# Layer norm's transposes for part of the tiles moved to DMA, tokens stored by tile, and the first roots placed ahead of the value weights

**Profiler page.** The page is one execution under the profiler, slowest core; times in us unless marked ns, Lnnn a source line. Parts: engine busy times, 40 slices in busy tenths (PEclk is TensorE's granted clock), DMA queues, the critical chain, the costliest instruction groups (busy, mean ns, idle before and its releaser), DMA issues.

```text
span 2404.8 us, 36570 instructions; the slowest of 8 cores (2396.0 to 2404.8 us)
## 1 busy us (share of the span) xinstructions
PE 2345.9 (98%) x11904; PEld 1110.1 (46%) x11904; DVE 1276.1 (53%) x2458; ACT 789.7 (33%) x1648; POOL 193.0 (8%) x313
## 2 busy tenths in 40 slices
PE   3999999999999999999999999999999999999998
PEld 2554555555444444444444444444444444444443
DVE  4521677778334676767665512166666656561212
ACT  2542788888322323232323000013333333310000
POOL 1110000000000100000000011020000000000101
PEclk9999999999999999999999999999999999999999
DMA  7720566794456799999964479795444444446885
GB/s 176 186 68 1 96 136 132 143 183 118 167 163 187 161 180 168 184 175 184 169 127 105 136 171 229 222 175 92 88 88 88 88 88 88 88 131 170 200 229 102
DMA packets 151493, 341.61 MB, mean 142 GB/s; under 512 B 18312, under 2 KB 57864, under 8 KB 147216
## 3 DMA queue, kind: packets, MB, share of 16 engines
q0 software_dynamic: 46272, 155.67, 39.9%
q1 hardware_dynamic: 102928, 179.42, 23.7%
q10 hardware_dynamic: 2112, 4.19, 0.6%
HBM read 396.32 MB, written 78.12 MB: 197 GB/s over the span
## 4 chain that ended last, share of the span: by engine, by line
PE 93%; DMA 3%; DVE 1%; issue 1%; ACT 1%; SPq 0%; POOL 0%; DVEq 0%; POOLq 0%; ACTq 0%
PE pb L654 44%; PE pb L734 21%; PE pb L551 8%; PE pb L535 8%; PE pb L487 3%; PE pb L500 3%; PE pb L573 1%; PE pb L587 1%; PE pb L746 1%; DMA dnsums<-dsum 1%; DMA xb<-xo 1%; DMA wot<-wot 1%; PE pb L473 1%; PE pb L641 0%; PE pb L609 0%
## 5 line engine op out<-in xcount | busy, mean ns | idle before, releaser
L654 PE MATMUL pb<-xh,wraw 128*128 128x512 f16 x2816 | 636.7, 379 | 0.0
L654 PE MATMUL pb<-xh,wsum 128*128 128x512 f16 x2112 | 486.5, 380 | 2.8 <-ACT ev L1290 2.8
L654 PEld LDWEIGHTS pb<-xh,wraw 128*128 128x128 f16 x2816 | 275.6, 98 | 332.3 <-issue 0.6
L654 PEld LDWEIGHTS pb<-xh,wsum 128*128 128x128 f16 x2112 | 206.9, 98 | 253.1 <-issue 4.9
L734 PE MATMUL pb<-dring,h 128*128 128x512 f16 x1408 | 305.9, 379 | 0.0
L535 PE MATMUL pb<-xg,wqb 128*128 128x512 f16 x1024 | 237.6, 379 | 2.8 <-ACT qao L1182 2.8
L551 PE MATMUL pb<-wot,qao 128*128 128x512 f16 x1024 | 227.6, 379 | 2.6 <-DMA wot<-wot 1.4
L734 PEld LDWEIGHTS pb<-dring,h 128*128 128x128 f16 x1408 | 137.7, 98 | 166.2
L734 PE MATMUL pb<-dring,hs 128*128 128x512 f16 x968 | 210.7, 379 | 0.0
L1290 ACT COPY ev<-pb 128x512 f32<-128x512 f32 x88 | 51.5, 585 | 393.0 <-PE pb L654 380.2
L979 DVE TENSOR_TENSOR ev<-ev,ev 128x512 f32<-128x512 f32 x88 | 60.9, 692 | 205.6 <-ACT ev L1302 205.6
(11 more groups left out here) (128 smaller groups left out, 2494.0 us busy)
## 6 DMA issues: line engine op xcount, KB each, us to landing
dring<-dnsums SPq DMA_DIRECT2D x297, 256.0 KB, 4.5
wraw<-gt POOLq DMA_DIRECT2D x44, 1024.0 KB, 9.7
wraw<-ut POOLq DMA_DIRECT2D x44, 1024.0 KB, 9.3
draw<-dnt POOLq DMA_DIRECT2D x44, 512.0 KB, 10.4
dnsums<-dsum SPq DMA_DIRECT2D x44, 512.0 KB, 10.1
dnsums<-draw SPq DMA_DIRECT2D x44, 384.0 KB, 8.4
xb<-xo SPq DMA_DIRECT2D x32, 512.0 KB, 8.6
x1t<-xo SPq DMA_DIRECT2D x16, 1024.0 KB, 7.8
```

The source lines that it names most:

```text
L654: i = pe.matmul(ph(bank), lhsT=w[:, c, :], rhs=x[:, :, c, :], start=(first and c == 0), stop=(c == 7), skip_group_check=True)
```

**Starting point.**

| what | value |
|---|---|
| median of 3 runs | 2408.46 us (2405.75 to 2498.2) |
| profiled execution: time, span of its slowest core | 2406.44 us, 2404.8 us |
| TensorE busy | 2345.9 us, 98% of the span |
| VectorE, ScalarE, GpSimd busy | 1276.1, 789.7, 193.0 us |
| TensorE idle before the first norm's transposes | 37.5 us |
| TensorE idle before the first quartet's fourth phase, until ScalarE's eviction (L1290) | 2.8 us |
| mean of a 512-column matmul: gate and up (L654, tokens by tile), queries (L535, 512 in one run) | 379 ns, 379 ns |
| bytes moved by DMA | 341.61 MB, mean 142 GB/s |

**Computes.**

```python
# per core: 2048 tokens of one sequence, a halo of 256 earlier tokens, 4 sink tokens; D = 2048
x = x + attn(layernorm(x), wq, wk, wv, wo)
x = x + ffn(layernorm(x), gate_w, up_w, down_w, gate_s, up_s, down_s)

def layernorm(x, eps=1e-5):                     # no weight, no bias
    m, v = mean(x, -1), var(x, -1)
    return (x - m) / sqrt(v + eps)

def attn(x, wq, wk, wv, wo):                    # 16 heads of 128, 4 key/value heads
    q, k, v = heads(x @ wq.T), heads(x @ wk.T), heads(x @ wv.T)
    mask = (k_pos <= q_pos) & ((k_pos < 4) | (k_pos >= q_pos - 255))
    return softmax(mask(q @ k.T / sqrt(128))) @ v  ->  @ wo.T

def ffn(x, ...):                                # 5632 inner features, ternary weights
    g, u = (x @ gate_w.T) * gate_s, (x @ up_w.T) * up_s
    return ((silu(g) * u) @ down_w.T) * down_s
```

**Modification.** From the eleventh tile of the order of `TILES` on (`T_DMA = 10`), the first norm's tiles are transposed by two DMA transposes each, issued by SyncE, in place of TensorE's 16 pieces and ScalarE's two copies. `xg` is laid out as four tiles of [feature piece, 128 tokens] in place of [feature piece, 512 tokens]. In the second norm `T_FIRST` goes from 3 to 8, so tiles 3 to 7 go by DMA too. GpSimd issues the value weights' loads ahead of its third root (one load) and its fourth (three), where all four stood ahead of the first root; each waits for a later input tile than before. ScalarE runs a small activation ahead of the first norm. The second norm's last apply moves behind the third eviction of the first quartet.

```diff
--- before.py
+++ after.py
@@ -137,7 +137,7 @@
 
 
     xgh = sb("xgh", 35072, [128, DC, HALO + SINK], F16)
-    xg = [sb(f"xg_{g}", 43392 + 16384 * g, [128, DC, 512], F16) for g in range(4)]
+    xg = [sb(f"xg_{g}", 43392 + 16384 * g, [128, 4, DC, 128], F16) for g in range(4)]
 
     kf = [sb(f"kf_{k}", off, [128, NBT - 1, KT], F16)
           for k, off in enumerate((108928, 113696, 118464, 141664))]
@@ -228,7 +228,7 @@
         return stack.enter_context(nc.semaphore(name))
 
 
-    m_const, m_gu = sem("m_const"), sem("m_gu")
+    m_const, m_gu, m_at = sem("m_const"), sem("m_gu"), [sem(f"m_at{i}") for i in range(2)]
     m_wk, m_wv = [sem(f"m_wk{h}") for h in range(4)], [sem(f"m_wv{i}") for i in range(4)]
     m_idh = sem("m_idh")
     m_x = [sem(f"m_x{i}") for i in range(4)]
@@ -305,6 +305,15 @@
 
     K_ORDER = [k for i in range(NBT) for k in keys_at(i)]
 
+    T_DMA = 10
+
+    def xnst_free(eng, i):
+
+        if i - 2 >= T_DMA:
+            eng.wait_ge(m_at[i % 2], 32 * ((i - 2 - T_DMA) // 2 + 1))
+        elif i >= 2:
+            eng.wait_ge(t_tr, 2 * (i - 1))
+
     def v_bank(i):
         return 4 + i if i in (2, 3) else 2 + i % 2
 
@@ -315,7 +324,7 @@
         if b == LAST:
             return xgh[:, :, HALO:HALO + SINK]
         g, j = divmod(b - 2, 4)
-        return xg[g][:, :, 128 * j:128 * j + 128]
+        return xg[g][:, j, :, :]
 
 
 
@@ -417,7 +426,7 @@
         return sum(x1_buf(k) == x1_buf(t) for k in range(t + 1))
 
 
-    T_FIRST = 3
+    T_FIRST = 8
 
 
     def store(eng, e):
@@ -480,7 +489,10 @@
             b = TILES[i]
             rw = a_rows(b)
             if part[0] == 0:
-                pe.wait_ge(a_tr, 2 * (i + 1))
+                if i < T_DMA:
+                    pe.wait_ge(a_tr, 2 * (i + 1))
+                else:
+                    pe.wait_ge(m_at[i % 2], 32 * ((i - T_DMA) // 2 + 1))
                 if i >= 4:
                     pe.wait_ge(a_v, i - 1)
             for dc in part:
@@ -498,7 +510,8 @@
                 pe.wait_ge(a_k, n - 1)
             for dc in range(DC):
                 k = pe.matmul(ph(4 + n % 2)[:, 0:ng], lhsT=wkt_sb[:, hc, dc, :],
-                              rhs=x[:, dc, :], start=(dc == 0), stop=(dc == DC - 1))
+                              rhs=x[:, dc, :] if G == 0 else x[:, :, dc, :],
+                              start=(dc == 0), stop=(dc == DC - 1))
             k.then_inc(t_k, 1)
 
         for i in range(2):
@@ -516,7 +529,7 @@
                 a_values(i, range(4 * part, 4 * part + 4))
         a_transposes(4)
         for i in range(5, NBT + 1):
-            if i < NBT:
+            if i < T_DMA:
                 a_transposes(i)
             a_values(i - 1)
             for G, hc in keys_at(i - 1):
@@ -532,7 +545,7 @@
                 elif n >= 2:
                     q_ready(pe, n - 2)
             for dc in range(8 * half, 8 * half + 8):
-                k = pe.matmul(ph(q_bank(n)), lhsT=wqb[s][:, dc, :], rhs=xg[g][:, dc, :],
+                k = pe.matmul(ph(q_bank(n)), lhsT=wqb[s][:, dc, :], rhs=xg[g][:, :, dc, :],
                               start=(dc == 0), stop=(dc == DC - 1))
             if half == 1:
                 k.then_inc(t_q, 1)
@@ -811,8 +824,7 @@
             dve.wait_ge(p_r1, i + 1)
             dve.tensor_scalar(nb, mean, rs, -1.0, ALU.mult, ALU.mult).then_inc(v_nb1, 1)
             dve.wait_ge(v_nb1, i + 1)
-            if i >= 2:
-                dve.wait_ge(t_tr, 2 * (i - 1))
+            xnst_free(dve, i)
             dve.tensor_scalar(xnst[i % 2][0:rw, 0:1024], x[0:rw, 0:1024], rs, nb,
                               ALU.mult, ALU.add).then_inc(v_norm, 1)
 
@@ -928,7 +940,6 @@
         def x_sums(sp):
             if sp == 0:
                 dve.wait_ge(m_xnt, 32 * T_FIRST)
-                dve.wait_ge(a_xt, 2 * (8 - T_FIRST))
             else:
 
                 dve.wait_ge(m_xh, 48)
@@ -1127,8 +1138,7 @@
         def ln1_apply(i):
             rw = a_rows(TILES[i])
             act.wait_ge(v_nb1, i + 1)
-            if i >= 2:
-                act.wait_ge(t_tr, 2 * (i - 1))
+            xnst_free(act, i)
             act.activation(xnst[i % 2][0:rw, 1024:2048], xbuf[i % 4][0:rw, 1024:2048], AF.Identity,
                            bias=bag[i % 2][0:rw, 4:5], scale=bag[i % 2][0:rw, 3:4]).then_inc(a_norm, 1)
 
@@ -1159,6 +1169,8 @@
                 act.copy(kf[hc][:, 4 * G - 2:4 * G + 2, 0:128], ph(4 + n % 2).rearrange(
                     "p (t k) -> p t k", t=4)).then_inc(a_k, 1)
 
+        act.wait_ge(m_const, 16)
+        act.activation(stats[:, 20:21], cst_sb[:, 1:2], AF.Identity)
         for i in range(4):
             ln1_apply(i)
             ln1_evacuate(i)
@@ -1265,9 +1277,10 @@
                 act.copy(dest, ph16(6 + hf).rearrange("p (c q) -> p c q", c=8)).then_inc(a_xt, 1)
 
         for t in range(O_IN // 4, NT):
-            ln2_apply(t)
             if t < NT - 1:
-                xt_copies(t)
+                ln2_apply(t)
+                if t >= T_FIRST:
+                    xt_copies(t)
 
         def gu_quartet(sp, q):
             Q, P, m = NQ * sp + q, NPAIR * sp + q // 2, q % 2
@@ -1294,6 +1307,8 @@
             act.copy(ev_p1[m], ph(X)).then_inc(a_sn, 1)
             act.wait_ge(t_ph, 7 * Q + 3)
             act.copy(ev_z5[m], ph(Z)).then_inc(a_sn, 1)
+            if Q == 0:
+                ln2_apply(NT - 1)
             act.wait_ge(t_ph, 7 * Q + 4)
             if Q == NQ:
                 act.wait_ge(m_out[0], 128)
@@ -1334,16 +1349,23 @@
 
     @blk.sync
     def _(sp_):
+        def a_dma_transposes(i):
+            sp_.wait_ge(v_norm, i + 1)
+            sp_.wait_ge(a_norm, i + 1)
+            for hf in range(2):
+                sp_.dma_start_transpose(out=a_dest(TILES[i])[:, 8 * hf:8 * hf + 8, :],
+                                        in_=xnst[i % 2][:, 1024 * hf:1024 * hf + 1024]
+                                        ).then_inc(m_at[i % 2], 16)
+
         for i in range(NBT):
             if i >= 4:
                 sp_.wait_ge(v_norm, i - 3)
                 sp_.wait_ge(a_norm, i - 3)
-            if i == 4:
-
-                sp_.wait_ge(m_wv[2], 16)
-            if i == 5:
-
-                sp_.wait_ge(m_wv[3], 16)
+            if i - 4 >= T_DMA:
+                a_dma_transposes(i - 4)
+            if i in (4, 5):
+
+                sp_.wait_ge(m_wv[i - 3], 16)
             b = TILES[i]
             sp_.dma_start(out=xbuf[i % 4][0:a_rows(b), 0:1024], in_=a_src(b)[:, 0:1024]
                           ).then_inc(m_x[i % 4], 16)
@@ -1351,6 +1373,8 @@
                           ).then_inc(m_y[i % 4], 16)
             if i == 0:
                 sp_.dma_start(out=cst_sb, in_=dcst).then_inc(m_const, 16)
+        for i in range(NBT - 4, NBT):
+            a_dma_transposes(i)
         sp_.dma_start(out=gs_sb, in_=dgs).then_inc(m_gu, 16)
         sp_.dma_start(out=us_sb, in_=dus).then_inc(m_gu, 16)
 
@@ -1399,8 +1423,10 @@
                     sp_.wait_ge(t_pv, 48)
                     for i in range(2):
                         sp_.wait_ge(m_dsum[i], 32 * (D_ATT // 2))
-                sp_.dma_start_transpose(out=xA11[0][:, t, :, :], in_=xnt[:, 0:1024]).then_inc(m_xnt, 16)
-                sp_.dma_start_transpose(out=xA12[0][:, t, :, :], in_=xnt[:, 1024:2048]).then_inc(m_xnt, 16)
+                for hf in range(2):
+                    x = ((xA11, xA12), (xA21, xA22))[t // 4][hf][0]
+                    sp_.dma_start_transpose(out=x[:, t % 4, :, :], in_=xnt[:, 1024 * hf:1024 * hf + 1024]
+                                            ).then_inc(m_xnt, 16)
             if t < 2:
                 x1_next(t, t + 2)
             if t == 2:
@@ -1450,13 +1476,6 @@
     @blk.gpsimd
     def _(pool):
         pool.dma_start(out=idh, in_=dide).then_inc(m_idh, 16)
-        for i in range(4):
-            if i < 2:
-
-                pool.wait_ge(m_y[(1, 3)[i]], 16)
-            pool.dma_start(out=wvt_sb[:, 4 * i:4 * i + 4, :], in_=dwvt[:, 4 * i:4 * i + 4, :],
-                           max_dma_last_dim=8192).then_inc(m_wv[i], 16)
-
         def ln1_rsqrt(i):
             rw = a_rows(TILES[i])
             var, ve, rs = (bag[i % 2][0:rw, k:k + 1] for k in (1, 2, 3))
@@ -1500,8 +1519,21 @@
                            ).then_inc(m_draw[u % 2], 16)
 
 
+        def wv_load(i):
+            pool.dma_start(out=wvt_sb[:, 4 * i:4 * i + 4, :], in_=dwvt[:, 4 * i:4 * i + 4, :],
+                           max_dma_last_dim=8192).then_inc(m_wv[i], 16)
+
         pool.wait_ge(m_const, 16)
         for i in range(NBT):
+            if i == 2:
+
+                pool.wait_ge(m_y[2], 16)
+                wv_load(0)
+            if i == 3:
+
+                pool.wait_ge(m_y[3], 16)
+                for k in range(1, 4):
+                    wv_load(k)
             if 5 <= i < 9:
 
                 pool.wait_ge(m_y[i % 4], 16 * (i // 4 + 1))
```

**Predicted.** TensorE, busy for 98% of the span, was taken to bound the kernel; 8.0 + 4.4 + 2.8 + 12 = 27 us off 2408 gave 2381 us, with 2369 to 2396 us in 8 cases of 10.

**Outcome.** The edit saved 0.76% of the run time.

The changed kernel takes 0.9924 of the time of the kernel before, with a 95% interval of 0.9904 to 0.9943: 18 us less on 2407.57 us, or about 2389 us. Some executions of both kernels show the cores of one die at a lower granted clock; the ratio leaves them out, and the plain median of the changed kernel (2410.98 us) does not. The forecast was 2381 us in a range of 2369 to 2396.

What follows compares the result with a forecast made beforehand.

Steps and rivals of the forecast that it cites:

- the one step that failed: First norm: DMA transposes land in 3.1 to 3.3 us a half, VectorE runs ahead, so they were expected to hide.
- The head: Kernel start: first root follows at once, value weights set the pace; three quarters of values end near 46 us; 12 us gained.
- Transposes off TensorE in the first norm: First norm: nine tiles lose sixteen transposes, 0.89 us a tile, from TensorE's chain; 8.0 us gained.
- The strongest way to slower: First norm: transposes among loads take some 20 us a tile, TensorE waits 13 us for each of nine; near 2500 us.
- Five tiles of the second norm: Second norm: five fewer tiles transposed on TensorE, 0.89 us each; 4.4 us gained.
- The first quartet: First quartet: with the last tile's apply behind three evictions, TensorE's wait for ScalarE's first eviction goes; 2.8 us gained.
- The new layout of the tokens: Projections: reading tokens in four runs of 128 costs nothing, as gate and up matmuls do so at 379 ns.

**Why the prediction was nearly right in time, and wrong in one step.**

The time came out at about 2389 us (0.9924 of the kernel before, 0.9904 to 0.9943), where 2381 us was forecast: a gain of 18 us and not of 27. It fell into the range of 2369 to 2396 us because the one step that failed cost less than the range's half-width, not because that step held. The main cause of what was gained is the head: with GpSimd's first roots ahead of its loads of value weights TensorE reaches its first keys at 55.5 us in place of 67.2. The main cause of what is missing is one collision: SyncE's DMA transposes of the first norm's twelfth tile meet GpSimd's four loads of query weights, and TensorE stands idle for 8.2 us, which eats the 8 us of transposes that had been taken off it. A stretch below runs from one stage's first matmul on TensorE to the next stage's, as a mean over the eight cores.

**The head (forecast 12 us): held.** The step was that the first root no longer stands behind GpSimd's waits for input tiles, and that the value weights, issued only a few us earlier, then set the pace. The first root moved from 25.9 to 8.9 us, the value matmuls of the first four tiles end at 46.2 us in place of 58.1, and the first keys come 11.7 us earlier on the mean of the cores; TensorE waits 5.3 us for a load of value weights there. With the query weights moved out of the way of the transposes, putting the value weights back ahead of the roots makes the kernel 12 us slower (0.9932 of the kernel before against 0.9882, by ratios from two chips), and its keys start at 67.6 us, where the changed kernel on the same chip has them at 56.0.

**Transposes off TensorE in the first norm (forecast 8.0 us): the removal held, the step behind it failed.** Nine tiles lose sixteen transposes of 0.89 us together on TensorE. The step behind it said that the DMA transposes in their place land in 3.1 to 3.3 us, that VectorE runs ahead, and that they would therefore hide. The landing time is the part that failed; the lead was shorter than told, and a pause cost more than itself:

- VectorE was ahead (it applied its half of the twelfth tile from 85.3 us on), but SyncE waits for ScalarE's half too before it issues either transpose, though each of the two reads one half. ScalarE applied its half from 92.7 us on, behind copies of values and keys that TensorE's own progress sets. The lead left was from 94.1 us, the issue, to 105.9 us, where TensorE had run out of other work. These 11.8 us would still have done: with the query weights moved, the same pair was issued at 95.1 us, landed by 102.7, and TensorE did not wait.
- The landing of 3.1 to 3.3 us was read from a quiet stretch in the second norm. In the first norm four loads of query weights had been issued at 90.5 us and an input tile at 90.9 us; the twelfth tile's two transposes took 15.74 us to issue, and the slower one landed 19.3 us after its issue began. GpSimd's loads held up the transposes that SyncE issued. The Trainium skill states in "DMA: Bandwidth & Descriptors", section "Issuing engines are not separate DMA queues", that transfers begun by different engines run on the same 16 DMA engines and interleave. The traces agree: without those loads in flight the same pair took 5.07 us to issue and not 15.74.
- A pause costs more than itself. The sixteen value matmuls behind the wait took 5.10 us in place of 3.45. The granted clock was 1.00, the upper of its two levels (2.4 GHz), for the 10 us from 96 us on, and 0.72, a mean of both levels (1.2 and 2.4 GHz), for the next 10 us, in which TensorE was busy for 1.82 us.

Together 8.2 and 1.65 us, 9.9 in all on the slowest core, against 8.0 gained: from first keys to first queries it took 1.8 us longer (124.2 in place of 122.4). That the loads of query weights are the cause is shown by moving them alone behind the last transpose: the wait is gone, the issue of the same pair takes 5.07 us, and the kernel gains 10 us more (0.9882 of the kernel before, measured on another chip). With the value weights put back ahead of the roots as well, and both kernels on one chip, first keys to first queries take 114.3 us where the changed kernel took 124.0: the collision costs 9.7 us. It is also 8.1 us shorter than in the kernel before, so the sum of the transposes was sized rightly. With all nineteen tiles back on TensorE the kernel takes 0.9916, no more than the changed one: here no gain from the DMA transposes shows as long as the query weights stay where they are.

**The strongest way to slower** was told as just this: transposes among loads that fill the DMA engines, some 20 us a tile, and 13 us of waiting for each of nine tiles. It happened for one tile in nine, which the forecast had no reason to expect: that it was not more was luck. The tile ahead had landed at 95.1 us, the query weights are loaded once, and the next tile's transposes landed at 121.5 us, 1.2 us before TensorE took up its values at 122.7; the chain of waits runs on without a pause from there.

**Five tiles of the second norm (forecast 4.4 us): held.** Five more tiles go by DMA, at 0.89 us of transposes each. The stretch from the first queries to the first quartet is 4.5 us shorter. There a transpose still lands in a median of 3.3 us, a tile gives it over 14 us of other matmuls to hide behind, and TensorE never waits for it.

**The first quartet (forecast 2.8 us): mechanism right, size too small.** With the last tile's apply behind three evictions TensorE's wait was to go, and it went. The stretch from the first quartet to the first down matmul is 3.4 us shorter. The forecast counted the idle time alone. In the kernel before, the eight matmuls behind it had taken 3.55 us, where eight usually take 1.89:

```profile
803.90 3.55 PE L654 MATMUL pb<-xh,wsum 128*128 128x512 f16 x8 [2.76 <-ACT ev L1290]
```

So wait and slow phase were 2.8 and 1.7 us; 0.4 and 0.6 us of small new waits are taken off again. With the second norm as before, the kernel takes 0.9956 against 0.9924 beside it, 8 us: this term and the five tiles'.

**The new layout of the tokens (forecast nothing): held.** The queries' matmuls, which read four runs of 128, have a mean of 379 ns in both profiles.

**What to carry to other kernels.**

When work moves from an engine to DMA, price it at the load that the DMA engines carry at the very place where it goes, and look up what every other engine issues there; a landing time from a quiet stretch is a lower bound. Ask of each input which engine delivers it last, not which runs ahead: where a transfer waits for two producers, the later one sets the lead. And price a pause of TensorE with the matmuls behind it, which ran about half as fast here after 2.8 us of waiting (3.55 us for eight) and at first after 8.2 (5.10 us for sixteen).

**What the runs showed of the hardware.**

The issue of a DMA transpose is not a fixed cost of the issuing engine. One of 128 tokens by 1024 features took SyncE 1.2 to 1.3 us when little else was in flight. Behind an input tile's load the first of a pair still took 1.2 to 1.8 us and the second 2.5 to 5.1; while the query weights were loading too, each took 7.8 to 7.9 us. During that time SyncE issues nothing else, so the next input tile's load was late as well: it left at 109.9 us, 16 us after the transposes ahead of it began to issue. The busy share of the DMA engines does not tell such a hold-up. In the 20 us from 96 us on it read 1.02 and 1.08 in the changed kernel, where TensorE waited 8.2 us, and 0.99 and 1.12 with the query weights late, where it did not wait.

On the chip with the lower clock the collision cost about the same, though the granted clock fell to 0.55 in one window of 10 us behind it: first keys to first queries took 129.0 us with it and the roots put back, 119.5 without it, a difference of 9.5 us against 9.7 on the other chip. That chip granted less also where TensorE had not been idle: 0.91 to 0.96 in four windows of 10 us in which it was busy throughout, with the query weights late. Why it granted less stays open.
